# A transformer block in one core: the order tables of all five engines laid out anew

## What was changed

Every table gets new rows A and B. The four gelu tasks of a batch, in slots 0, 5 and 7 of A before, stand together in slot 3, on PE and on ACT. The steps that are not full (t = -1, 0, 1 and t = 15 to 18) get rows of their own, found by `tasks_of`. Waits that relied on the old order become explicit. No task is added or left out; the MLP of the last batch still runs in step 18. The diff, with the tables of their own cut to two sections of the end on PE:

```diff
 SP_PLAN = {
-    "A": [("gate_a", 0, 1), ("gate_m", -3, 4), ("max_y1", -2, 8), ("x_in", 2, 9), ("k_x", 1, 10), ("max_x0", 0, 11),
-          ("q_y0", -1, 12), ("q_y1", -1, 13), ("q_x", 1, 15)],
-    "B": [("max_x1", 0, 0), ("c_in", 1, 1), ("max_y0", -1, 4), ("k_y", 0, 4), ("out", -3, 4)],
+    "A": [("max_y1", -2, 3), ("k_x", 1, 3), ("gate_a", 0, 3), ("max_x0", 0, 5), ("q_y0", -1, 5), ("q_x", 1, 6),
+          ("q_y1", -1, 9), ("max_x1", 0, 10), ("x_in", 2, 11), ("max_y0", -1, 11), ("gate_m", -2, 14)],
+    "B": [("k_y", 0, 4), ("c_in", 1, 12), ("out", -3, 13)],
...
 PE_PLAN = {
-    "A": [("up0a", -3, 0), ("up1a", -3, 0), ("up0b", -3, 0), ("up1b", -3, 0), ("pv_x3", -1, 1),
-          ("v_xa", 0, 2), ("v_xb", 0, 2), ("T_x", 1, 3), ("up2a", -3, 3), ("up2b", -3, 5), ("out_xa", -1, 5),
-          ("out_xb", -1, 5), ("k_xa", 1, 7), ("k_xb", 1, 7), ("up3a", -3, 7), ("up3b", -3, 7), ("pv_y0", -2, 7),
-          ("T_y", -1, 8), ("pv_y1", -2, 9), ("q_ya", -1, 9), ("q_yb", -1, 9), ("q_xa", 1, 12),
-          ("q_xb", 1, 13), ("pv_y2", -2, 14)],
-    "B": [("pv_y3", -2, 0), ("v_ya", -1, 1), ("v_yb", -1, 1), ("down0a", -3, 1), ("down0b", -3, 3),
-          ("T_c", 0, 3), ("out_ya", -2, 5), ("out_yb", -2, 5), ("pv_x0", 0, 5), ("k_ya", 0, 7), ("k_yb", 0, 7),
-          ("pv_x1", 0, 8), ("T_m", -2, 10), ("down1a", -3, 12), ("down1b", -3, 14),
-          ("pv_x2", 0, 14)],
+    "A": [("pv_x3", -1, 1), ("v_xa", 0, 1), ("v_xb", 0, 2), ("up0a", -3, 3), ("up0b", -3, 3), ("up1a", -3, 3),
+          ("up1b", -3, 3), ("up2a", -3, 3), ("up2b", -3, 3), ("up3a", -3, 3), ("up3b", -3, 3), ("T_x", 1, 3),
+          ("out_xa", -1, 5), ("out_xb", -1, 5), ("pv_y0", -2, 5), ("k_xa", 1, 7), ("k_xb", 1, 7), ("T_y", -1, 8),
+          ("pv_y1", -2, 9), ("q_ya", -1, 10), ("q_yb", -1, 12), ("q_xa", 1, 12), ("q_xb", 1, 14), ("v_ya", -1, 14),
+          ("v_yb", -1, 14), ("pv_y2", -2, 15), ("pv_y3", -2, 15)],
+    "B": [("down0a", -3, 0), ("down0b", -3, 2), ("T_c", 0, 2), ("out_ya", -2, 4), ("out_yb", -2, 4), ("pv_x0", 0,
+          5), ("k_ya", 0, 7), ("k_yb", 0, 7), ("pv_x1", 0, 9), ("T_m", -2, 11), ("down1a", -3, 11), ("down1b", -3,
+          13), ("pv_x2", 0, 15)],
...
+    "AB+1": [("down1b", -4, 1), ("pv_y0", -2, 5), ("up0a", -3, 10), ("up0b", -3, 10), ("up1a", -3, 10), ("up1b", -3,
+          10), ("up2a", -3, 10), ("up2b", -3, 12), ("up3a", -3, 12), ("up3b", -3, 12), ("pv_y1", -2, 12), ("down0a",
+          -3, 12)],
+    "AB+2": [("out_ya", -3, 0), ("out_yb", -3, 0), ("T_m", -3, 2), ("down1a", -4, 9), ("down1b", -4, 11), ("up0a",
+          -3, 13), ("up0b", -3, 13), ("up1a", -3, 13), ("up1b", -3, 13), ("up2a", -3, 13), ("up2b", -3, 13),
+          ("up3a", -3, 13)],
+    "BB+0": [("out_ya", -2, 1), ("out_yb", -2, 2), ("T_m", -2, 11), ("down1a", -3, 13)],
+    "BB+1": [("pv_y2", -2, 2), ("pv_y3", -2, 3), ("down0b", -3, 15)],
+    "BB+2": [("up3b", -3, 3), ("down0a", -3, 7), ("down0b", -3, 11), ("down1a", -3, 13), ("down1b", -3, 13)],
...
 ACT_PLAN = {
-    "A": [("up0", -3, 0), ("up1", -3, 0), ("v_x", 0, 2), ("T_x", 1, 3), ("up2", -3, 5),
-          ("k_x", 1, 6), ("up3", -3, 7), ("T_y", -1, 7), ("q_y", -1, 9), ("q_x", 1, 13)],
-    "B": [("v_y", -1, 2), ("T_c", 0, 3), ("k_y", 0, 7), ("T_m", -2, 12)],
+    "A": [("v_x", 0, 2), ("up0", -3, 3), ("up1", -3, 3), ("up2", -3, 3), ("up3", -3, 3), ("T_x", 1, 3), ("k_x", 1,
+          7), ("T_y", -1, 8), ("q_y", -1, 12), ("q_x", 1, 14), ("v_y", -1, 15)],
+    "B": [("T_c", 0, 2), ("k_y", 0, 7), ("T_m", -2, 15)],
...
 DVE_PLAN = {
-    "A": [("pt_x1", -1, 0), ("pn_x1", -1, 1), ("po_x1", -1, 3), ("stats_c", 0, 4), ("out_x", -1, 5),
-          ("stats_y", -1, 5), ("norm_y", -1, 7), ("max_x0", 0, 7), ("k_x", 1, 7), ("T_y", -1, 8), ("pt_y0", -2, 8), ("q_y", -1, 10),
-          ("max_x1", 0, 15), ("pn_y0", -2, 15), ("q_x", 1, 15), ("po_y0", -2, 15)],
-    "B": [("pt_y1", -2, 1), ("pn_y1", -2, 1), ("po_y1", -2, 3), ("down0", -3, 3), ("T_c", 0, 4), ("out_y", -2, 5),
-          ("stats_m", -2, 5), ("max_y0", -1, 7), ("k_y", 0, 8), ("pt_x0", 0, 10), ("pn_x0", 0, 12), ("down1", -3, 13),
-          ("max_y1", -1, 15), ("stats_x", 2, 15), ("po_x0", 0, 15)],
+    "A": [("pt_x1", -1, 0), ("pn_x1", -1, 1), ("max_y1", -2, 2), ("po_x1", -1, 2), ("stats_c", 0, 3), ("out_x", -1,
+          5), ("stats_y", -1, 5), ("norm_y", -1, 7), ("k_x", 1, 8), ("T_y", -1, 8), ("max_x0", 0, 10), ("pt_y0", -2,
+          12), ("q_y", -1, 12), ("pn_y0", -2, 12), ("q_x", 1, 13), ("po_y0", -2, 15), ("pt_y1", -2, 15)],
+    "B": [("pn_y1", -2, 0), ("po_y1", -2, 2), ("down0", -3, 2), ("max_x1", 0, 2), ("T_c", 0, 3), ("out_y", -2, 4),
+          ("stats_m", -2, 5), ("max_y0", -1, 8), ("k_y", 0, 9), ("pt_x0", 0, 11), ("pn_x0", 0, 13), ("down1", -3,
+          13), ("stats_x", 2, 15), ("po_x0", 0, 15)],
...
 POOL_PLAN = {
-    "A": [("gate", -1, 0), ("norm_x", 1, 3), ("T_x", 1, 4), ("x2_bias", -3, 4), ("x_bias", 0, 5), ("root_y", -1, 15)],
-    "B": [("norm_c", 0, 0), ("sum0", -3, 6), ("norm_m", -2, 6), ("T_m", -2, 10), ("sum1", -3, 11),
-          ("x1_bias", -1, 13)],
+    "A": [("x1_bias", -2, 0), ("norm_x", 1, 1), ("T_x", 1, 1), ("root_y", -1, 3), ("x2_bias", -3, 4), ("norm_c", 0,
+          8), ("x_bias", 0, 8), ("norm_m", -2, 13), ("sum1", -3, 15), ("gate", 0, 15)],
+    "B": [("sum0", -3, 0), ("T_m", -2, 10)],
...
 def within(b):
     return 0 <= b < B
+
+
+def tasks_of(plan, letter, t):
+
+    for key in (f"{letter}{t}", f"{letter}B{t - B:+d}"):
+        if key in plan:
+            return plan[key]
+    return plan[letter]
 
 
 def counts():
@@ -78,7 +188,7 @@
             if within(attend[1]):
                 scores[attend] = n[2]
                 n[2] += NH
-            for name, shift, _ in PE_PLAN[letter]:
+            for name, shift, _ in tasks_of(PE_PLAN, letter, t):
                 if not within(t + shift):
                     continue
                 stage = name[:-1] if name[:-1] in HALVED else name
@@ -270,7 +380,7 @@
         def run(plan, letter, t, slot, tasks):
             for s in range(NH):
                 slot(s)
-                for name, shift, at in plan[letter]:
+                for name, shift, at in tasks_of(plan, letter, t):
                     if at == s and within(t + shift):
                         tasks[name](t + shift)
 
@@ -318,14 +428,13 @@
 
             def half_stack(half, b):
 
-                if half == 0:
-                    sp.wait_ge(s_hi["q_y"], b + 1)
+                sp.wait_ge(s_hi["q_y"], b + 1)
                 if b == 0:
                     sp.wait_ge(s_zero, 5)
                 if b >= 1:
                     sp.wait_ge(s_score_full, SCORES["y", b - 1] + PAIRS * (half + 1))
                 for c, part in enumerate((HI, HI, LO)):
-                    if half == 0 and part == LO:
+                    if part == LO:
                         sp.wait_ge(s_lo["q_y"], b + 1)
                     sp.dma_start(QS["y"][b % 2][c:c + 125:4, 4 * half:4 * half + 4, :].bitcast(fp32),
                                  SQ["y"][:, part, half, :].bitcast(fp32)).then_inc(s_load[f"q_y{half}"], 16)
@@ -338,6 +447,8 @@
                     sp.dma_start(rows[:, :, i, :], MT[s][32 * i:32 * i + 2 * PAIRS, half, :]).then_inc(s_row[s][half], 16)
 
             def load_gate_a(b):
+                if b == 0:
+                    sp.wait_ge(s_gateD, 32)
                 if b > 0:
                     sp.wait_ge(s_gated, b)
                     sp.wait_ge(s_x_bias, b)
@@ -346,6 +457,7 @@
 
             def load_gate_m(b):
                 if b > 0:
+                    sp.wait_ge(s_y[0], b)
                     sp.wait_ge(s_y[1], b)
                     sp.wait_ge(s_x2_bias, b)
                 sp.dma_start(gate_m[:, :, :], d_gate[b:b + 1, 2 * H:4 * H].rearrange("a (k n) -> a k n", k=2)
@@ -552,6 +664,8 @@
                 return {name + "a": first, name + "b": second}
 
             def columns(w, k, blk, b, i, to):
+                if b == 0 and i == 0:
+                    pe.wait_ge(s_wlo, {"x": 1, "y": 3, "c": 4, "m": 5}[k])
                 pe.wait_ge(s_xT[k], b + 1)
                 n = 0
                 for c in range(CB):
@@ -563,6 +677,9 @@
                 return last
 
             def values(w, c0, k, b, a, to):
+                if b == 0 and a == 0:
+                    pe.wait_ge(s_wlo, 2 if k == "x" else 4)
+                pe.wait_ge(s_xT[k], b + 1)
                 n = 0
                 for c in range(CB):
                     for p, q in PARTS:
@@ -666,12 +783,6 @@
             pe.wait_ge(s_silu, 4)
             modulation(0, score_bank[0], (0, 1, 2, 3), raw_m1)
             for t in range(FIRST, LAST + 1):
-                if t == -1:
-                    pe.wait_ge(s_wlo, 1)
-                if t == 0:
-                    pe.wait_ge(s_wlo, 4)
-                if t == 3:
-                    pe.wait_ge(s_wlo, 5)
                 section("A", t, "x", t, "y", t - 2)
                 if t == 0:
                     pe.wait_ge(s_rowsC, 1)
@@ -847,6 +958,7 @@
             def turned(s, half, b):
```

(122 more changed lines are left out.)

## The computation

```python
shift_a, scale_a, gate_a, shift_m, scale_m, gate_m = split(silu(c) @ W_mod + b_mod, 6)
q, k, v = split((ln(x) * (1 + scale_a) + shift_a) @ W_qkv + b_qkv, 3)
x = x + gate_a * (softmax(q @ k.T * hd**-0.5) @ v @ W_proj + b_proj)     # per head
q_c = ln(x) @ W_qc + b_qc
k_c, v_c = split(ln(context) @ W_kvc + b_kvc, 2)
x = x + softmax(q_c @ k_c.T * hd**-0.5) @ v_c @ W_cproj + b_cproj        # per head
h = gelu_tanh((ln(x) * (1 + scale_m) + shift_m) @ W_mlp1 + b_mlp1)
x = x + gate_m * (h @ W_mlp2 + b_mlp2)
```

## Where the time went without the edit

| what | value |
| --- | --- |
| time, median of 3 runs (lowest to highest) | 932.71 us (931.3 to 935.7) |
| the profiled execution: its own time; its span | 935.06 us; 933.3 us |
| PE busy | 856.6 us (92%), 7088 matmuls |
| DVE busy | 629.2 us (67%) |
| ACT busy | 571.2 us (61%) |
| POOL busy | 350.9 us (38%) |
| chain that ended last, by engine | PE 60%; ACT 18%; DVE 9%; POOL 7%; issue 4% |

### Profiler output for the unedited kernel

How to read it: one execution, slowest core, us unless ns; L and a number is a source line. 1 busy time by engine, 2 the same in 40 slices (tenths; PEclk the granted TensorE clock), 3 DMA queues, 4 the chain that set the end, 5 groups by cost and what they waited for, 6 DMA issues and landing times.

```text
span 933.3 us, 19104 instructions
## 1 busy us (share of the span) xinstructions
PE 856.6 (92%) x7088; PEld 641.2 (69%) x7088; DVE 629.2 (67%) x1370; ACT 571.2 (61%) x994; POOL 350.9 (38%) x400
## 2 busy tenths in 40 slices
PE   5687899999999999999999999999999999988867
PEld 4456666777777777677777777776777776765646
DVE  4637888777778677777777777777777777735110
ACT  3152557768495857667684958576676848481612
POOL 5614135354351716153533517161535333221212
PEclk9767999999999999999999999999999999997879
DMA  6531332322322222323222222223232121101001
GB/s 219 186 110 64 108 101 83 105 83 72 97 86 95 88 88 70 126 69 104 90 71 93 90 93 86 87 69 125 71 112 83 61 95 47 52 26 34 24 0 34
DMA packets 79783, 79.26 MB, mean 85 GB/s; under 512 B 12681, under 2 KB 74250, under 8 KB 79306
## 3 DMA queue, kind: packets, MB, share of 16 engines
q1 hardware_dynamic: 79402, 77.50, 25.4%
q10 hardware_dynamic: 288, 0.54, 0.2%
HBM read 22.82 MB, written 4.26 MB: 29 GB/s over the span
## 4 chain that ended last, share of the span: by engine, by line
PE 60%; ACT 18%; DVE 9%; POOL 7%; issue 4%; SPq 1%; DMA 1%; POOLq 0%; DVEq 0%; ACTq 0%
PE bank L559 13%; PE bank L589 12%; PE scan L645 12%; PE pv L602 7%; PE bank L569 6%; ACT P L780 5%; POOL xn_y L433 4%; ACT L742 4%; PE bank L580 4%; PE score L655 3%; PE bank L540 3%; ACT HH L742 3%; ACT L780 2%; DVE MX_x L936 2%; ACT SK L734 1%
## 5 line engine op out<-in xcount | busy, mean ns | idle before, releaser
L780 ACT ACTIVATE P<-score 128x512 f32<-128x512 f32 x512 | 286.8, 597 | 197.9 <-PE score L655 193.8
L936 DVE TENSOR_REDUCE MX_x<-scan 128x2 fp32r<-128x512 f32 x256 | 169.8, 678 | 63.6 <-PE scan L645 63.6
L936 DVE TENSOR_REDUCE MX_y<-scan 128x2 fp32r<-128x512 f32 x256 | 167.2, 679 | 49.4 <-PE scan L645 49.2
L559 PE MATMUL bank<-xT_y,W 128*128 128x256 f32 x960 | 136.8, 293 | 5.3 <-DVE xT_y L834 4.8
L645 PE MATMUL scan<-KS_x,QS_x 63*128 63x256 f32 x512 | 117.5, 331 | 20.9 <-DVE MX_x L936 16.8
L484 POOL TENSOR_TENSOR y<-y,x_bias 128x256 f32<-128x256 f32 x32 | 23.4, 730 | 301.3 <-DVE y L902 301.3
L559 PEld LDWEIGHTS bank<-xT_y,W 128*128 128x128 f32 x960 | 122.6, 195 | 17.7 <-issue 12.9
L589 PE MATMUL bank<-w_down,HH 128*128 128x256 f32 x512 | 130.2, 401 | 1.0 <-ACT HH L742 1.0
L655 PE MATMUL score<-QS_y,KS_y 64*128 64x256 f32 x512 | 114.0, 325 | 7.2 <-ACT P L780 7.2
L645 PEld LDWEIGHTS scan<-KS_x,QS_x 63*128 63x128 f32 x512 | 74.3, 192 | 66.0 <-DVE MX_x L936 30.3
L645 PE MATMUL scan<-KS_y,QS_y 63*128 63x256 f32 x512 | 105.6, 317 | 6.7 <-DVE MX_y L936 5.2
(11 more groups left out here) (112 smaller groups left out, 1273.2 us busy)
## 6 DMA issues: line engine op xcount, KB each, us to landing
KS_x<-SK SPq DMA_DIRECT2D x96, 128.0 KB, 2.1
QS_x<-SQ_x SPq DMA_DIRECT2D x96, 128.0 KB, 2.1
KS_y<-SK SPq DMA_DIRECT2D x96, 128.0 KB, 2.1
QS_y<-SQ_y SPq DMA_DIRECT2D x96, 128.0 KB, 2.1
x_in<-in_x SPq DMA_DIRECT2D x16, 256.0 KB, 2.6
c_in<-in_ctx SPq DMA_DIRECT2D x16, 256.0 KB, 2.7
gate_a<-d_gate SPq DMA_DIRECT2D x16, 256.0 KB, 3.4
gate_m<-d_gate SPq DMA_DIRECT2D x16, 256.0 KB, 3.6
```

The costliest lines, as they stand in the source:

```text
L559: last = nc.tensor.matmul(to[:, i * N:(i + 1) * N], w[p][:, c, (blk + i) * 128:(blk + i + 1) * 128], xT[k][:, q, c, :], start=(n == 0), st ...
L780: nc.scalar.activation(P[:, s % 8, :, :].rearrange("p a n -> p (a n)"), score_bank[s % 2][:, :], ACT.Exp, scale=SCALE).then_inc(s_exp, 1)
L936: nc.vector.tensor_reduce(MX[s1][:, half, col:col + NB], scan_bank[n % NSCAN][:, :].rearrange("p (a n) -> p a n", a=NB), AXIS.X, ALU.max, ...
```

## Measured

The edit saved 3.8% of the run time.

The kernel after takes 898.13 us (median of 4 runs, 895.62 to 900.95) against 933.15 us for the kernel before measured with it; the ratio is 0.9624 with a 95% interval of 0.9586 to 0.9662. The profiled execution took 899.01 us, its span is 897.2 us.

A forecast was written before the change was run, and what follows sets the result against it. The prediction took TensorE to bound the full steps, busy 48.55 of 50 us. From 932.7 us it took 9 for full steps and 9 for both ends, giving 914.7, say 915 us, between 893 and 938.

The forecast's parts named there:

- Full steps: In the full steps, half of TensorE's visible idle time (about 19 us over 650 us) goes: 9 us off.
- Gelus: One block of gelus removes some 60 of ScalarE's 91 table loads, 77 us, nearly all beside running matmuls.
- The way to a slower kernel: Four fills and a table load hold back scores and scans: 1 us in each of 15 steps, 948 us.
- Start: At the kernel's start, the waits for transfers and weights stay; 2 us off.
- End: In the tail, the last batch's chain stays serial but the batch before it fills its gaps; 7 us off.

## Review

### Why the kernel became faster, and where the forecast was off

**What caused the 35 us.** Mostly the tables for the steps that are not full, and for the rest the new full rows in the full steps. With the new full rows in every step and no tables of their own the kernel took 927.6 us, against 933.2 before and 898.1 after. So the full rows alone give 5.6 us and the tables of the ends 29.5 us. Taking away the start's alone costs 14.0 us, the end's alone 20.6 us. But some 7 us of what the tables of the end give only undo what the new full rows lose there. Set against the kernel before, for the same work, the two traces part the 36.1 us into some 12.9 at the start, 11.6 in twelve full steps and 11.6 at the end: the ends hold two thirds.

**Full steps: 9 us forecast, 11.6 us measured, by another route.** The forecast was half of PE's visible idle time. The step went from 51.27 to 50.3 us. But visible idle time fell by only 0.2 us a step (11.3 to 9.7 us per 400 us of full flow), some 3 us in twelve steps; the other 0.7 us a step was inside PE's busy time, and no run shows what it was. So the size came out near by luck and not by its derivation: idle time as shown is no ceiling for what a new order can give.

**Gelus: that their loads are hidden was right.** The forecast put them beside running matmuls. With the gelu replaced by a function that needs no table load, the kernel before took 927.4 us and the step stayed at 51.2 us: 91 loads, 117 us of ACT, cost 5 us in all. The same replacement in the kernel after gave 898.8 us, no change. The block isn't a gain in itself either: put alone into the kernel before it made 963.9 us, 32 us slower, and taken apart in the kernel after it made 938.3 us, 40 us slower. A block is good or bad by what else stands in the slots. The Trainium skill ("ScalarE: Activation LUTs", section "Rules for kernel authors") advises to do all of one table set before switching; the loads did fall from 91 to 31, but here that rule, followed alone, cost 3% of the time.

**The way to a slower kernel was real.** The forecast named the loss of scans and scores around four fills in a row, with 948 us, if nothing was won at the ends. The block alone in the old rows gave 963.9 us: 2.5 us a step, not 1. The reason named, that engines idle through the block and owe their slots afterwards, is part of it at most: PE's waits for maxima went from 4.4 to 12.4 us per 400, and the tasks had been taken out of other slots. Cutting the reduction to half of the keys took back 0.7 of the 2.5 us a step; no run explains the rest. The new full rows avoid the loss; that they do it by refilling the slots is argued, not shown.

**Start: 2 us forecast, 13 us by the two traces: the term that was mis-sized.** The forecast said "The start waits for transfers and weights, which stay". They didn't stay: without the start's tables the kernel took 912.2 us in place of 898.1. What was shortened against the kernel before lies mainly between the first two batches' values (41.0 us before, 31.6 after), where VectorE had waited 5.30 us for ScalarE's part of a weight and PE 2.79 us behind it; which entries of the tables did it wasn't isolated. What is isolated is a trap of the new full rows: with them at the start, SP loads the second batch's input behind the first queries, and VectorE waits 8.00 us for it. The old rows didn't have it. SP's start table alone brought the values of the first batch back from 38.6 to 32.0 us. And the forecast priced only idle time. Of the 13 us, 9.4 are less idle time and some 3.5 are the same matmuls done at a mean granted clock of 0.92 for 0.87. The Trainium skill ("TensorE: Matmul & The Clock Gate", part 1) says that the array falls to half its clock when it has been idle and comes back by activity. The traces agree in so far as more idle time goes with the lower clock: between 40 and 60 us PE is idle 3.6 us and the clock is 0.50 without the start tables, and 1.6 us and 0.89 with them. Six matmuls of a projection take 1.65 us at the lower and 0.97 us at the higher level.

**End: 7 us forecast, some 11.6 us measured.** The mechanism, work of the batch before put into the gaps of the last one while its own chain stays serial, wasn't isolated, but the traces fit it: behind the last batch's last transpose the kernel takes 24.8 us before and 24.1 us after, so nearly all of the gain lies ahead of it. There PE's waits for exponentials fell from 8.6 to 2.7 us. What was shown is that the order of POOL counts: in the new full rows the last batch's split stands behind sums that wait for a projection, and PE waits 4.09 us, a wait that the kernel before doesn't have. With the start's rows of SP and the end's rows of POOL alone the kernel took 915.0 us instead of 927.6, and the end 156.9 us instead of 167.5. Which of the other engines' entries carries the rest, some 8 us for the same work, wasn't tried.

**Total.** 9 + 7 + 2 = 18 us were forecast; the medians moved by 35 us and the two traces by 36.1. Of the 18 us that the traces have beyond the forecast, 10.9 are the start's, 4.6 the end's and 2.6 the full steps'; by the scatter between traces with the same tables, a few us may belong to another part.
